# Normed activations loaded back in 128-row pieces, the first buffer in the place of Wk and Wv, and a spare block for W2's gathers

## The chip, the cores and the metric

One Trainium2 chip. The same program runs on all 8 cores; each core works on one sequence of 8192 tokens by 1024 channels, and the cores don't exchange data. The metric is the device time in microseconds of the slowest core.

## The reference

```python
x = x + attn(layernorm(x)); x = x + ffn(layernorm(x))          # per sequence, eps 1e-5
# attn: 16 heads of 64, 256 features per head
q, k, v = xn@Wq+bq, xn@Wk+bk, xn@Wv+bv
q', k' = exp(q@wq_feat), exp(k@wk_feat)
context = einsum('bnhf,bnhd->bhfd', k', v);  D_inv = 1/(q'·sum_n k' + 1e-6)
out = (q' @ context) * D_inv @ Wproj + bproj
# ffn: one of 8 experts for a whole sequence
scores = mean_n(y) @ Wr + br;  e = argmax(scores)
h = relu(y @ W1[e] + b1[e]);  out = h @ W2[e] + b2[e]           # 1024 -> 4096 -> 1024
```

Inputs and output are float32; matmul operands are bfloat16 on the chip.

## The kernel before

Everything large lives in one SBUF arena, whose bytes are used again by later stages. The program of each engine is written out by hand, in order, and engines wait for each other by semaphores only. Four stages follow one another on TensorE (PE).

**First pass of the attention** (k, v and the context, `feat_k`, `ctx_mm`, `v_mm`) and **second pass** (q, the attended values, the projection: `feat_q`, `att_mm`, `proj_mm`) walk over 128 steps each, one step for 512 tokens and two heads. In step m of the second pass SP, which issues nearly all plain transfers in one queue, issues in this order: a load of the stored transposed x (every eighth step), a transpose of attended values inside SBUF (`transpose_att`, line 286), and in even steps a store of x1 (the input of the FFN's residual, line 292), a store of normed y to the DRAM scratch `y_scr` (line 297) and a load of x (line 254). VectorE (DVE) adds the projection to x, takes the statistics and norms y; GpSimd (POOL) adds the bias to x and sums y over the tokens for the router.

**The router** comes when the last y is summed: two matmuls, a row of tiny VectorE instructions, and the chosen expert's row indices. GpSimd then gathers W1 of this expert in 16 blocks of 128 rows by 2048 (`gather_w`, line 1122; float32 in DRAM, bfloat16 in SBUF), at most four in flight.

**FFN 1** computes h in 128 units of (1024 tokens) x (256 of the hidden channels): 8 token blocks k, 16 units j in each. Each unit is a 2x2 block product with seven products in place of eight, 28 matmuls of 512 columns. It needs sums and differences of blocks of the operands: `w1_combine(j)` once for each W1 block (lines 703 to 709), and `y_combine(k, step)` in four steps for each token block (lines 718 to 727). The transposed y of token block k comes back from `y_scr` by `ldy(k)`, one transposing transfer of 1024 by 1024 values (line 363), into one of two buffers `yraw`. `ldy(0)` and `ldy(1)` stand in SP's queue straight behind the last store of y; `ldy(k+1)` stands in unit 2 of block k. In `h_sum` (line 733) and a ScalarE (ACT) instruction (line 491) h is put into one of three staging tiles `hst`, and SP stores it (line 414) to `h_scr`: store u stands in SP's queue behind everything that SP issued before, and unit u + 3 may not write its tile before store u has landed:

```python
if u >= 3:
    dve.wait_ge(s_hst[u % 3], 16 * (u // 3))      # in h_sum; ACT has the same wait
```

**FFN 2** computes the output in 32 groups of 256 tokens, again with seven products (16 matmuls each, line 1037), from h loaded back by SP (`ldh0`, `ldh1`, lines 385 and 391). The output tiles `o_t` start from x1 (`ldx1`, line 402, free to load only when all units of FFN 1 are summed and stored), to which GpSimd adds b2 (line 1146). W2's 16 blocks take the places of W1's blocks one by one: gather j waits until FFN 1 has used W1's block j for the last time (semaphore `s_p[3]`), and `w2_combine(j)` (lines 747 to 753) follows it. The first matmul of FFN 2 waits for all 16 combinations.

The buffers as bytes of a partition: Wk, Wv, Wq, Wproj at 0 to 65536, x at 65536 to 98304, xn and the attended values, transposed x, kq at 98304 to 147456. In the FFN, W1 and W2 lie at 0 to 65536, their combinations at 65536 to 114688, and the two y (later h) buffers at 114688 and 143360, 28672 bytes each.

Of the kernel before, what the change touches and what calls it, by code (L numbers as in the profile page):

```python
# [33 lines left out]
def build_program():  # L34
# [35 lines left out]

    arena = sb("arena", [128, 100352], BF16)
    wqf = sb("wqf_s", [128, FD], BF16)
# [49 lines left out]
    ysum = fv(arena, 192960, 128, 1024)  # L122
    wr8_sb = fv(arena, 0, 8, 1024)
    prod8 = fv(arena, 8192, 8, 1040)
# [4 lines left out]
    wcb = [bvw(arena, 65536 + 16384 * i, 128, 8192) for i in range(3)]  # L129
    w1s2, w1s3, w1s4 = [w.rearrange("p (j dc f) -> p j dc f", dc=4, f=128) for w in wcb]  # L130
    w2t2, w2t3, w2t4 = [w.rearrange("p (j c) -> p j c", c=512) for w in wcb]
    buf = [114688, 143360]
    yraw = [bvw(arena, o, 128, 8192).rearrange("p (dc t) -> p dc t", t=TOKP) for o in buf]
# [112 lines left out]
    def sp_prog(sp):  # L246
# [48 lines left out]
        def store_y(k):  # L295
            sp.wait_ge(s_yaff, k + 1)
            sp.dma_start(out=y_scr[k * 128:(k + 1) * 128, :], in_=ytile[k % 3]
                         ).then_inc(s_yst[k % 3], 16)

        for s in range(4):  # L300
            load_x(0, s)
# [31 lines left out]
        for m in range(NS + 15):  # L333
            if m % 8 == 0 and m // 8 + 2 < NG:
                load_xnT(m // 8 + 2)
            if 1 <= m <= NS:
                transpose_att(m - 1)
            if m % 2 == 0 and 11 < m and (m - 12) // 2 < NSUB:
                store_x1((m - 12) // 2)
            if m % 2 == 0 and 13 < m and (m - 14) // 2 < NSUB:  # L340
                store_y((m - 14) // 2)
            if m % 2 == 0 and m >= 14 and (m + 2) // 2 < NSUB:
                load_x(NG + (m + 2) // 8, ((m + 2) // 2) % 4)
            if m == 0:
                sp.wait_ge(s_kq, NS)
                sp.dma_start(out=wr8_sb, in_=wrt_d[:, :]).then_inc(s_wr, 16)

        def ldy(k):
            if k == 0:
                sp.wait_ge(s_feat, 2 * NS)  # L350
                sp.wait_ge(s_kq, 2 * NS)
            elif k == 1:
                sp.wait_ge(s_c, 2 * NS)
                sp.wait_ge(s_ys, NSUB)
                for r in range(2):
                    sp.wait_ge(s_at[r], 16 * NS // 2)
                for r in range(3):
                    sp.wait_ge(s_yst[r], 16 * ((NSUB - 1 - r) // 3 + 1))
            else:
                sp.wait_ge(s_p[3], 16 * (k - 1))  # L360
            for r in range(3):
                sp.wait_ge(s_yst[r], 16 * ((8 * k + 7 - r) // 3 + 1))
            sp.dma_start_transpose(out=yraw[k % 2], in_=y_scr[k * TOKP:(k + 1) * TOKP, :]  # L363
                                   ).then_inc(s_ldy[k % 2], 16)

        ldy(0)
        ldy(1)
        for b in range(2):
# [151 lines left out]
    def dve_prog(dve):  # L520
# [85 lines left out]
        def y_apply(k):  # L606
# [3 lines left out]
            normalize(NSUB + k, xsub(NG + k // 4, k % 4), ytile[k % 3], s_yaff)  # L610

        dve.memset(epscol[:], 1e-5).then_inc(s_ms, 1)
        dve.memset(ones_row[0:1, :], 1.0).then_inc(s_ms, 1)
# [30 lines left out]
        for m in range(NS + 14):  # L644
# [66 lines left out]

        def y_combine(k, step):
            b = k % 2
            b11, b12 = yraw[b][:, 0:4, 0:512], yraw[b][:, 0:4, 512:1024]
            b21, b22 = yraw[b][:, 4:8, 0:512], yraw[b][:, 4:8, 512:1024]
            if step == 0:
                dve.wait_ge(s_ldy[b], 16 * (k // 2 + 1))
                i_c = dve.tensor_tensor(yt3[b], b22, b12, ALU.subtract)
            elif step == 1:
                dve.wait_ge(s_ycomb, 4 * k + 1)  # L720
                i_c = dve.tensor_tensor(b12, b12, b11, ALU.subtract)
            elif step == 2:
                dve.wait_ge(s_ycomb, 4 * k + 2)
                i_c = dve.tensor_tensor(yt2[b], b22, b12, ALU.subtract)
            else:
                dve.wait_ge(s_ycomb, 4 * k + 3)
                i_c = dve.tensor_tensor(yt4[b], b21, yt2[b], ALU.subtract)
            i_c.then_inc(s_ycomb, 1)

        def h_sum(u, f, t, bank, snap, s_out):  # L730
# [11 lines left out]
        def w2_combine(j):  # L742
            b11, b12 = wblk[:, j, 0:512], wblk[:, j, 512:1024]
            b21, b22 = wblk[:, j, 1024:1536], wblk[:, j, 1536:2048]
            dve.wait_ge(s_gw2[j % 4], 16 * (j // 4 + 1))
            dve.wait_ge(s_p[3], NU1 - 15 + j)
            c3 = mark(dve.tensor_tensor(w2t3[:, j, :], b22, b12, ALU.subtract))
# [3 lines left out]
            c2 = mark(dve.tensor_tensor(w2t2[:, j, :], b22, b12, ALU.subtract))  # L751
            dve.wait_ge(s_d, c2)
            dve.tensor_tensor(w2t4[:, j, :], b21, w2t2[:, j, :], ALU.subtract  # L753
                              ).then_inc(s_w2comb, 1)
# [53 lines left out]
        h_combine(0, 0)  # L808
        for j in range(13, 16):
            w2_combine(j)  # L810
# [37 lines left out]
    def pe_prog(pe):  # L848
# [154 lines left out]
        for q in range(NU1 + 1):  # L1003
# [23 lines left out]
            if q < NU1:  # L1027
# [5 lines left out]
                group1(bX[q % 2], False, w1s3[:, j, :, :], yt3[b], s_p[7])  # L1033

        def group2(bank, first, wt, mv, done):
            for i in range(16):
                i_m = pe.matmul(bank, wt[:, i, :], mv[:, i, :], start=(first and i == 0),  # L1037
                                stop=(i == 15), skip_group_check=True)
            i_m.then_inc(done, 1)

        for q in range(NU2 + 1):
            if q < NU2:
                b = q % 2
                h4 = hraw[b]
                if q == 0:
                    pe.wait_ge(s_w2comb, 16)
                    pe.wait_ge(s_h21, NU1)
# [3 lines left out]
                if q >= 2:  # L1051
                    pe.wait_ge(s_o21, q - 1)
                group2(bX[q % 2], True, h4[:, :, 0, 0:128], wblk[:, :, 0:512], s_q[1])
# [3 lines left out]
                group2(bZ[q % 2], True, h4[:, :, 1, 0:128], wblk[:, :, 1024:1536], s_q[2])  # L1057
            if q >= 1:
# [3 lines left out]
            if q < NU2:  # L1062
                pe.wait_ge(s_oA, q + 1)
                pe.wait_ge(s_hcomb, 4 * q + 3)
                group2(bX[q % 2], False, hs2[b], w2t2, s_q[6])
            if q >= 1:
                pe.wait_ge(s_o22, u + 1)
                pe.wait_ge(s_hcomb, 4 * u + 4)
                group2(bY[u % 2], False, hs4[u % 2], wblk[:, :, 1536:2048], s_q[3])
            if q < NU2:  # L1070
                if q >= 2:
                    pe.wait_ge(s_o12, q - 1)
                group2(bY[q % 2], True, h4[:, :, 0, 128:256], wblk[:, :, 512:1024], s_q[5])
                pe.wait_ge(s_oB, q + 1)
                group2(bX[q % 2], False, hs3[b], w2t3, s_q[7])

    def pool_prog(pool):
# [42 lines left out]

        def gather_w(src, j, done):
            pool.indirect_dma_start(out=wblk[:, j, :], out_offset=None, in_=src[:, :],  # L1122
                                    in_offset=IndirectOffsetOnAxis(ap=idxw[:], axis=0),
                                    element_offset=j * 128 * 2048).then_inc(done, 16)

        gather_w(w1_d, 0, s_gw1[0])
        pool.indirect_dma_start(out=b1sel[:, :], out_offset=None, in_=b1_d[:, :],
                                in_offset=IndirectOffsetOnAxis(ap=idxb1[:], axis=0)
                                ).then_inc(s_gb1, 16)
        for j in range(1, 16):  # L1130
            if j >= 4:
                pool.wait_ge(s_gw1[j % 4], 16 * (j // 4))
            gather_w(w1_d, j, s_gw1[j % 4])
# [83 lines left out]
```

## Time and profile before

| What | Value |
|---|---|
| runs of the kernel before | 3366.34, 2929.57 and 3370.03 us; median 3366.34 us |
| the profiled execution | 2907.42 us |
| its span, slowest core (core 0) | 2905.8 us; the cores 2889.0 to 2905.8 us |
| mean granted TensorE clock | 0.983 to 0.986 of full speed |
| PE busy | 2723.1 us (94% of the span) |
| DVE, ACT, POOL busy | 1441.8, 1052.8, 486.4 us |
| bytes moved by DMA | 432.91 MB, mean 149 GB/s |

The profile is one execution. A row of a timeline gives start and duration in microseconds, engine, line of the kernel, operation, and in brackets how long the engine had been idle and what released it. SPq and POOLq are the engines that issue a DMA; the duration of an SPq row is the time of the issue (from the first to the last one's end where a row has several), not of the transfer. Rows of a timeline that merge several instructions end in their count.

### The profile page before, as it was taken

Reading aid. Unit: us, or ns where it says so; the run is one execution under the profiler, and the core shown is the slowest. Engines: PE = TensorE matmul, PEld = TensorE weight load, DVE = VectorE, ACT = ScalarE, POOL = GpSimd, SP = SyncE. Lnnn points to the kernel's source line nnn. Section 1 sums busy time; section 2 is a strip of 40 time slices with the busy share of each in tenths; the row PEclk is TensorE's granted clock in tenths of the full one; section 3 lists DMA queues with packets and bytes.
Section 4 is the critical chain, followed back from the end, with each engine's and each line's share of the span. In section 5 each row is a group of like instructions: output and inputs, shape, how many; then the busy total and the mean of one; then the engine's idle time right before and its main releaser. Section 6 shows DMA issues by size and latency. Waiting matters only on the chain.

```text
span 2905.8 us, 49798 instructions; the slowest of 8 cores (2889.0 to 2905.8 us)
## 1 busy us (share of the span) xinstructions
PE 2723.1 (94%) x16588; PEld 1267.4 (44%) x16902; DVE 1441.8 (50%) x2584; ACT 1052.8 (36%) x1538; POOL 486.4 (17%) x241
## 2 busy tenths in 40 slices
PE   3999999999999999835999999999979999999999
PEld 1444444454444444412444444444434444444444
DVE  2444444424777776743655455545643333333333
ACT  1555666566555555412444444444400000000000
POOL 0000000101455555521000000000121111111111
PEclk9999999999999999967999999999999999999999
DMA  9666544415778877797323432343855555555553
GB/s 196 165 140 142 118 108 115 113 58 119 204 201 200 200 202 192 190 134 135 113 92 116 116 116 89 116 117 99 194 164 174 174 174 174 174 174 175 174 174 129
DMA packets 353434, 432.91 MB, mean 149 GB/s; under 512 B 215180, under 2 KB 285212, under 8 KB 340900
## 3 DMA queue, kind: packets, MB, share of 16 engines
q1 hardware_dynamic: 332660, 370.31, 47.5%
q0 software_dynamic: 11312, 25.84, 5.8%
q10 hardware_dynamic: 9216, 33.56, 2.8%
q8 instruction: 144, 2.36, 0.3%
q14 instruction: 102, 0.84, 0.1%
HBM read 236.84 MB, written 167.77 MB: 139 GB/s over the span
## 4 chain that ended last, share of the span: by engine, by line
PE 88%; DMA 4%; SPq 4%; DVE 2%; issue 2%; ACT 0%; POOL 0%; DVEq 0%; ACTq 0%; POOLq 0%
PE pf L1037 23%; PE pf L999 20%; PE pkq L865 15%; PE pvp L880 7%; PE pvp L952 7%; DMA hscr<-arena 3%; PE pf L892 2%; SPq L363 2%; PE pf L904 2%; PE pc L920 2%; PE pc L935 2%; PE pvp L1037 2%; PE pkq L1037 2%; PE pvp L999 2%; PE pkq L999 2%
## 5 line engine op out<-in xcount | busy, mean ns | idle before, releaser
L999 PE MATMUL pf<-arena 128*128 128x512 bf16 x3010 | 687.2, 381 | 71.2 <-DVE arena L709 31.8
L1037 PE MATMUL pf<-arena 128*128 128x512 bf16 x3010 | 667.0, 380 | 19.2 <-DVE arena L753 12.1
L450 ACT ACTIVATE arena<-pf 128x1024 bf16<-128x1024 f32 x512 | 496.2, 1021 | 447.2 <-PE pf L892 230.5
L999 PEld LDWEIGHTS pf<-arena 128*128 128x128 bf16 x3072 | 301.3, 98 | 436.3 <-issue 79.5
L865 PE MATMUL pkq<-arena 128*128 128x512 bf16 x1899 | 458.1, 380 | 9.9 <-issue 7.7
L1037 PEld LDWEIGHTS pf<-arena 128*128 128x128 bf16 x3072 | 300.8, 98 | 380.6 <-issue 19.9
L814 DVE SCALAR_TENSOR_TENSOR arena<-pf,arena 128x512 f32<-128x512 f32 x192 | 132.8, 692 | 430.2 <-PE pf L1037 418.2
L733 DVE SCALAR_TENSOR_TENSOR arena<-pf,arena 128x512 bf16<-128x512 f32 x256 | 176.8, 691 | 276.4 <-ACT arena L503 152.2
L865 PEld LDWEIGHTS pkq<-arena 128*128 128x128 bf16 x1984 | 173.7, 98 | 253.8 <-issue 78.0
L1146 POOL TENSOR_TENSOR arena<-arena 128x1024 f32<-128x1024 f32 x64 | 149.6, 2359 | 609.1 <-DMA arena<-x1scr 609.1
L1100 POOL TENSOR_TENSOR arena<-arena 128x1024 f32<-128x1024 f32 x64 | 150.4, 2352 | 603.8 <-DMA arena<-x 603.8
L952 PE MATMUL pvp<-arena 128*128 128x512 bf16 x941 | 224.6, 380 | 6.1 <-DMA arena<-arena 3.3
L880 PE MATMUL pvp<-arena 128*128 128x512 bf16 x920 | 218.3, 379 | 2.1
L529 DVE BATCH_NORM_STATS2 stats<-arena 128x6 f32<-128x512 f32 x256 | 170.7, 688 | 52.0 <-DMA arena<-x 38.8
L503 ACT ACTIVATE arena<-pf,b1sel 128x512 f32<-128x512 f32 x128 | 88.0, 687 | 244.9 <-PE pf L999 244.9
L1106 POOL TENSOR_TENSOR arena<-arena 128x1024 f32<-128x1024 f32 x64 | 148.7, 2323 | 123.3 <-DVE arena L539 123.2
L1122 POOL DMA_INDIRECT arena<-w,idxw x32 | 31.0, 968 | 818.5 <-PE pf L999 747.3
L557 DVE TENSOR_TENSOR arena<-pvp,arena 128x512 bf16<-128x512 f32 x120 | 83.3, 694 | 157.1 <-PE pvp L880 157.1
L539 DVE TENSOR_SCALAR arena<-arena,mv,rstd 128x1024 bf16<-128x1024 f32 x128 | 154.9, 1210 | 10.7 <-ACT rstd L435 10.2
L491 ACT ACTIVATE arena<-pf,b1sel 128x512 bf16<-128x512 f32 x128 | 88.0, 687 | 137.7 <-PE pf L999 136.6
L952 PEld LDWEIGHTS pvp<-arena 128*128 128x128 bf16 x984 | 88.3, 98 | 92.7 <-issue 5.9
L573 DVE SCALAR_TENSOR_TENSOR arena<-pc,arena 128x260 f32<-128x260 f32 (+1 forms) x120 | 51.4, 428 | 148.6 <-PE pc L920 148.5
(105 smaller groups left out, 2187.8 us busy)
## 6 DMA issues: line engine op xcount, KB each, us to landing
arena<-x SPq DMA_DIRECT2D x128, 512.0 KB, 5.9
hscr<-arena SPq DMA_DIRECT2D x128, 512.0 KB, 2.9
arena<-hscr SPq DMA_DIRECT2D x64, 1024.0 KB, 6.4
x1scr<-arena SPq DMA_DIRECT2D x64, 512.0 KB, 4.4
arena<-x1scr SPq DMA_DIRECT2D x32, 1024.0 KB, 9.4
out<-arena ACTq DMA_DIRECT2D x64, 512.0 KB, 4.3
xtscr<-arena SPq DMA_DIRECT2D x16, 1024.0 KB, 7.9
arena<-xtscr SPq DMA_DIRECT2D x16, 1024.0 KB, 7.2
```

Source lines behind the costliest of these rows:

```text
L450: act.activation(kp[n % 2][par], PF[:, par * 1024:par * 1024 + 1024], AF.Exp).then_inc(s_exp, 1)
L529: return mark(dve.bn_stats(stats[k % 4][:, 6 * half:6 * half + 6], x_ap[:, half * 512:half * 512 + 512]))
L539: dve.tensor_scalar(dst, x_ap, mv[k % 4][:, 0:1], rstd[k % 4][:], ALU.subtract, ALU.mult).then_inc(done, 1)
L733: dve.scalar_tensor_tensor(hq(u, f, t), bank.rearrange("p (g t) -> p g t", t=256), 1.0, snap.rearrange("p (g t) -> p g t", t=256), ALU.mul ...
L865: i_m = pe.matmul(kq_bank(idx), w[:, dc, i * 128:(i + 1) * 128], xnT[G % 2][:, dc, :], start=(dc == 0), stop=(dc == 7))
L880: i_m = pe.matmul(vp_bank(idx), xnT[g % 2][:, dc, s * 128:(s + 1) * 128], wv_v[:, dc, half * 512:half * 512 + 512], start=(dc == 0), stop= ...
L952: i_m = pe.matmul(vp_bank(NS + p), attT[g % 2][:, dc, s * 128:(s + 1) * 128], wp_v[:, dc, half * 512:half * 512 + 512], start=(dc == 0), s ...
L999: i_m = pe.matmul(bank, wt[:, dc, :], mv[:, dc, :], start=(first and dc == 0), stop=(dc == 3), skip_group_check=True)
L1037: i_m = pe.matmul(bank, wt[:, i, :], mv[:, i, :], start=(first and i == 0), stop=(i == 15), skip_group_check=True)
L1100: pool.tensor_tensor(xsub(G, s), xsub(G, s), bprep, ALU.add).then_inc(s_xb, 1)
L1106: pool.tensor_tensor(ysum, ysum, ytile[k % 3], ALU.add).then_inc(s_ys, 1)
L1146: pool.tensor_tensor(o_t[g % 3][:, t * D:(t + 1) * D], o_t[g % 3][:, t * D:(t + 1) * D], b2rep, ALU.add).then_inc(s_b2, 1)
```

## The change

`yraw`'s first buffer moves to bytes 0 to 28672, where Wk and most of Wv lie; those two weights are last read in the first pass. W1/W2 and their combinations move up by 28672 bytes, and the arena grows by 7168 bytes for one spare W2 block with its three combinations. A W2 block j of 1 to 15 now lies where W1's block j - 1 was; block 0 lies in the spare place.

`ldy` becomes a transfer of 128 rows, `ldy(k, r)`. The eight pieces of block 0 are issued in the odd steps 33 to 47 of the second pass, those of block 1 in units 2 to 9 of block 0 of FFN 1, and so on for each block. The four steps of `y_combine(0)` are done in steps 60, 64, 68 and 72 of the second pass, the others two units later than before. W2's gather j and its combination come one unit earlier, and the first matmuls of FFN 2 wait for 14 of the 16 combinations; the two last blocks' raw weights are waited for inside the first product, the two last combinations before the product that reads them. W1's gathers from block 9 on wait for the stores of x1, whose tiles now lie there.

```diff
-    buf = [114688, 143360]
+    buf = [0, 143360]
-    wraw = bvw(arena, 0, 128, 32768)
+    wraw = bvw(arena, 28672, 128, 32768)
+    w2b = [bvw(arena, 200704, 128, 2048)] + [wblk[:, j, :] for j in range(15)]
...
+        def ldy(k, r):
+            if k == 0:
+                sp.wait_ge(s_kq, NS)
+            elif k == 1:
...
+            else:
+                sp.wait_ge(s_p[3], 16 * (k - 1))
+            sub = 8 * k + r
+            sp.wait_ge(s_yst[sub % 3], 16 * (sub // 3 + 1))
+            sp.dma_start_transpose(out=yraw[k % 2][:, :, r * 128:(r + 1) * 128],
+                                   in_=y_scr[sub * 128:(sub + 1) * 128, :]
+                                   ).then_inc(s_ldy[k % 2], 16)
...
+            if m % 2 == 1 and 33 <= m < 49:
+                ldy(0, (m - 33) // 2)
-        ldy(0)
-        ldy(1)
...
-            if j == 2 and k >= 1 and k + 1 < NTP:
-                ldy(k + 1)
+            if 2 <= j < 10 and k + 1 < NTP:
+                ldy(k + 1, j - 2)
...
+            if m in (60, 64, 68, 72):
+                y_combine(0, (m - 60) // 4)
...
         w1_combine(0)
-        for step in range(4):
-            y_combine(0, step)
...
-                if k + 1 < NTP and 9 <= j < 13:
-                    y_combine(k + 1, j - 9)
-            if q >= NU1 - 13 and q < NU1:
-                w2_combine(q - (NU1 - 13))
+                if k + 1 < NTP and 11 <= j < 15:
+                    y_combine(k + 1, j - 11)
+            if q >= NU1 - 14 and q < NU1:
+                w2_combine(q - (NU1 - 14))
...
+                if done is s_q[1] and i >= 14 and not seen_w2:
+                    pe.wait_ge(s_gw2[i % 4], 64)
...
-                    pe.wait_ge(s_w2comb, 16)
+                    pe.wait_ge(s_w2comb, 14)
...
+            if j == 9:
+                for b in range(2):
+                    for s in range(4):
+                        pool.wait_ge(s_x1st[b][s], 16 * (NG // 2))
...
-            pool.wait_ge(s_p[3], NU1 - 15 + j)
-            gather_w(w2_d, j, s_gw2[j % 4])
+            if j >= 1:
+                pool.wait_ge(s_p[3], NU1 - 16 + j)
+            gather_w(w2_d, j, w2b[j], s_gw2[j % 4])
```

## Rows read from the trace of the kernel before

**Rows 1.** The page's 40 slices: busy tenths of PE, granted clock.
```profile
PE   3999999999999999835999999999979999999999
PEclk9999999999999999967999999999999999999999
```
**Rows 2.** What PE waited for, 1240 to 1370 us: total, times, longest.
```profile
PE pf L999 <- DVE arena L709: 31.8, 3, 25.9
PE pf L999 <- DVE arena L727: 30.4, 1, 30.4
```
**Rows 3.** Timeline from the router on: transposing loads, gathers, first combinations, first matmuls, first stores.
```profile
1246.87 65.85 SPq L363 DMA_TRANSPOSE arena<-yscr  x2
...
1260.64 1.04 POOL L1122 DMA_INDIRECT arena<-w,idxw  x1 [0.85 <-POOL idxb L1118]
...
1281.42 0.42 DVE L703 TENSOR_TENSOR arena<-arena 128x512 bf16<-128x512 bf16 x1 [22.21 <-DMA arena<-w,idxw]
...
1287.34 1.23 DVE L727 TENSOR_TENSOR arena<-arena 128x2048 bf16<-128x2048 bf16 x1
...
1288.71 1.87 PE L999 MATMUL pf<-arena 128*128 128x512 bf16 x4 [30.41 <-DVE arena L727]
...
1296.48 1.03 PE L999 MATMUL pvp<-arena 128*128 128x512 bf16 x4
...
1302.52 1.03 PE L999 MATMUL pkq<-arena 128*128 128x512 bf16 x4
...
1313.27 81.99 SPq L414 DMA_DIRECT2D hscr<-arena  x10
```
**Rows 4.** Timeline further on: gathers going on, h_sum released by stores, steady pace again.
```profile
1325.97 0.94 POOL L1122 DMA_INDIRECT arena<-w,idxw  x1 [34.81 <-DMA arena<-w,idxw]
...
1346.74 0.94 POOL L1122 DMA_INDIRECT arena<-w,idxw  x1 [1.99 <-DMA arena<-w,idxw]
1347.15 0.69 DVE L733 SCALAR_TENSOR_TENSOR arena<-pkq,arena 128x512 bf16<-128x512 f32 x1 [5.95 <-DMA hscr<-arena]
...
1358.70 0.69 DVE L733 SCALAR_TENSOR_TENSOR arena<-pvp,arena 128x512 bf16<-128x512 f32 x1 [6.82 <-DMA hscr<-arena]
...
1364.05 1.15 PE L999 MATMUL pkq<-arena 128*128 128x512 bf16 x3 [0.22 <-issue]
```
**Rows 5.** The eight transposing loads from y_scr (line 363): issue time, time to landing.
```profile
L363 SPq DMA_TRANSPOSE arena<-yscr x8: 8417/8574/53864, 1246.9 to 1925.9; - x8
DMA to landing us min/median/max: 10.5/10.9/66.6
```
**Rows 6.** The page's DMA issues: count, KB each, median us to landing.
```profile
hscr<-arena SPq DMA_DIRECT2D x128, 512.0 KB, 2.9
```
**Rows 7.** Busy by stretch: PE, PEld, DVE, ACT, POOL, clock, DMA share, GB/s.
```profile
796.00:870.00 74.00, 73.41 (x568) 33.78 (x578) 55.52 (x97) 43.75 (x65) 36.40 (x16) 1.00 0.78 200
1290.00:1325.00 35.00, 23.66 (x100) 9.99 (x100) 11.86 (x27) 10.31 (x15) 0.95 (x1) 0.84 1.24 81
1340.00:1365.00 25.00, 18.78 (x62) 7.25 (x63) 9.64 (x23) 6.18 (x9) 3.78 (x4) 0.78 0.76 187
```
**Rows 8.** What VectorE waited for in the second pass, 796 to 870 us.
```profile
DVE den L581 <- PE pc L935: 6.6, 9, 1.0
DVE arena L599 <- PE pvp L952: 4.7, 11, 0.5
```
**Rows 9.** Timeline of the end of FFN 1 and the start of FFN 2.
```profile
2079.45 0.69 DVE L733 SCALAR_TENSOR_TENSOR arena<-pvp,arena 128x512 bf16<-128x512 f32 x1 [7.20 <-DMA hscr<-arena]
...
2084.62 5.30 PE L999 MATMUL pf<-arena 128*128 128x512 bf16 x16 [4.58 <-DVE arena L733]
...
2119.56 0.43 DVE L747 TENSOR_TENSOR arena<-arena 128x512 bf16<-128x512 bf16 x1 [2.69 <-DMA arena<-w,idxw]
```
**Rows 10.** The chain of waits, 2100 to 2140 us: start, duration, what.
```profile
2112.01 8.43 DMA hscr<-arena
...
2120.56 4.78 DMA arena<-x1scr
```

More of the change, by code:

```diff
@@ L69, in sem @@
         return ctx.enter_context(nc.semaphore(name))
-    arena = sb("arena", [128, 100352], BF16)
+    arena = sb("arena", [128, 103936], BF16)
     wqf = sb("wqf_s", [128, FD], BF16)
@@ L122, in build_program @@
     ysum = fv(arena, 192960, 128, 1024)
-    wr8_sb = fv(arena, 0, 8, 1024)
-    prod8 = fv(arena, 8192, 8, 1040)
-    wraw = bvw(arena, 0, 128, 32768)
+    wr8_sb = fv(arena, 28672, 8, 1024)
+    prod8 = fv(arena, 32768, 8, 1040)
+    wraw = bvw(arena, 28672, 128, 32768)
     wblk = wraw.rearrange("p (j x) -> p j x", x=2048)
     w1b = wraw.rearrange("p (j dc f) -> p j dc f", dc=8, f=256)
-    wcb = [bvw(arena, 65536 + 16384 * i, 128, 8192) for i in range(3)]
+    wcb = [bvw(arena, 94208 + 16384 * i, 128, 8192) for i in range(3)]
     w1s2, w1s3, w1s4 = [w.rearrange("p (j dc f) -> p j dc f", dc=4, f=128) for w in wcb]
-    w2t2, w2t3, w2t4 = [w.rearrange("p (j c) -> p j c", c=512) for w in wcb]
-    buf = [114688, 143360]
+    w2b = [bvw(arena, 200704, 128, 2048)] + [wblk[:, j, :] for j in range(15)]
+    w2t2, w2t3, w2t4 = [[bvw(arena, 204800 + 1024 * i, 128, 512)]
+                        + [w[:, 512 * j:512 * j + 512] for j in range(15)]
+                        for i, w in enumerate(wcb)]
+    w2q11, w2q12, w2q21, w2q22 = [[w[:, c:c + 512] for w in w2b]
+                                  for c in (0, 512, 1024, 1536)]
+    buf = [0, 143360]
     yraw = [bvw(arena, o, 128, 8192).rearrange("p (dc t) -> p dc t", t=TOKP) for o in buf]
@@ L298, in store_y @@
                          ).then_inc(s_yst[k % 3], 16)
+        def ldy(k, r):
+            if k == 0:
+                sp.wait_ge(s_kq, NS)
+            elif k == 1:
+                sp.wait_ge(s_c, 2 * NS)
+                sp.wait_ge(s_ys, NSUB)
+                for a in range(2):
+                    sp.wait_ge(s_at[a], 16 * NS // 2)
+                for a in range(3):
+                    sp.wait_ge(s_yst[a], 16 * ((NSUB - 1 - a) // 3 + 1))
+            else:
[5 more added lines that the diff above has]
+                                   ).then_inc(s_ldy[k % 2], 16)
         for s in range(4):
@@ L344, in sp_prog @@
             if m == 0:
-                sp.wait_ge(s_kq, NS)
+                sp.wait_ge(s_vp, NS)
                 sp.dma_start(out=wr8_sb, in_=wrt_d[:, :]).then_inc(s_wr, 16)
[L348 to L364, printed above, removed]
-        ldy(0)
-        ldy(1)
+            if m % 2 == 1 and 33 <= m < 49:
+                ldy(0, (m - 33) // 2)
         for b in range(2):
@@ L610, in y_apply, with y_combine @@
             normalize(NSUB + k, xsub(NG + k // 4, k % 4), ytile[k % 3], s_yaff)
+        def y_combine(k, step):
+            b = k % 2
+            b11, b12 = yraw[b][:, 0:4, 0:512], yraw[b][:, 0:4, 512:1024]
+            b21, b22 = yraw[b][:, 4:8, 0:512], yraw[b][:, 4:8, 512:1024]
+            if step == 0:
+                dve.wait_ge(s_ldy[b], 128 * (k // 2 + 1))
+                i_c = dve.tensor_tensor(yt3[b], b22, b12, ALU.subtract)
+            elif step == 1:
+                dve.wait_ge(s_ycomb, 4 * k + 1)
+                i_c = dve.tensor_tensor(b12, b12, b11, ALU.subtract)
+            elif step == 2:
+                dve.wait_ge(s_ycomb, 4 * k + 2)
+                i_c = dve.tensor_tensor(yt2[b], b22, b12, ALU.subtract)
+            else:
+                dve.wait_ge(s_ycomb, 4 * k + 3)
+                i_c = dve.tensor_tensor(yt4[b], b21, yt2[b], ALU.subtract)
+            i_c.then_inc(s_ycomb, 1)
         dve.memset(epscol[:], 1e-5).then_inc(s_ms, 1)
@@ L710, in w1_combine @@
                               ).then_inc(s_wcomb, 1)
[L712 to L728, printed above, removed]
         def h_sum(u, f, t, bank, snap, s_out):
@@ L750, in w2_combine @@
             dve.wait_ge(s_d, c1)
[L751 removed]
+            c2 = mark(dve.tensor_tensor(w2t2[j], b22, b12, ALU.subtract))
             dve.wait_ge(s_d, c2)
[L753 removed]
+            dve.tensor_tensor(w2t4[j], b21, w2t2[j], ALU.subtract
                               ).then_inc(s_w2comb, 1)
@@ L808, in dve_prog @@
         h_combine(0, 0)
-        for j in range(13, 16):
+        for j in range(14, 16):
             w2_combine(j)
@@ L1033, in pe_prog @@
                 group1(bX[q % 2], False, w1s3[:, j, :, :], yt3[b], s_p[7])
+        seen_w2 = []
         def group2(bank, first, wt, mv, done):
             for i in range(16):
-                i_m = pe.matmul(bank, wt[:, i, :], mv[:, i, :], start=(first and i == 0),
+                if done is s_q[1] and i >= 14 and not seen_w2:
+                    pe.wait_ge(s_gw2[i % 4], 64)
+                i_m = pe.matmul(bank, wt[:, i, :], mv[i], start=(first and i == 0),
                                 stop=(i == 15), skip_group_check=True)
@@ L1052, in pe_prog @@
                     pe.wait_ge(s_o21, q - 1)
-                group2(bX[q % 2], True, h4[:, :, 0, 0:128], wblk[:, :, 0:512], s_q[1])
+                group2(bX[q % 2], True, h4[:, :, 0, 0:128], w2q11, s_q[1])
+                seen_w2.append(q)
                 pe.wait_ge(s_ldh1[b], 16 * (q // 2 + 1))
@@ L1064, in pe_prog @@
                 pe.wait_ge(s_hcomb, 4 * q + 3)
+                if q == 0:
+                    pe.wait_ge(s_w2comb, 16)
                 group2(bX[q % 2], False, hs2[b], w2t2, s_q[6])
@@ L1119, in pool_prog, with gather_w @@
         pool.wait_ge(s_idx, 4)
-        def gather_w(src, j, done):
-            pool.indirect_dma_start(out=wblk[:, j, :], out_offset=None, in_=src[:, :],
+        def gather_w(src, j, dst, done):
+            pool.indirect_dma_start(out=dst, out_offset=None, in_=src[:, :],
                                     in_offset=IndirectOffsetOnAxis(ap=idxw[:], axis=0),
                                     element_offset=j * 128 * 2048).then_inc(done, 16)
-        gather_w(w1_d, 0, s_gw1[0])
+        gather_w(w1_d, 0, wblk[:, 0, :], s_gw1[0])
         pool.indirect_dma_start(out=b1sel[:, :], out_offset=None, in_=b1_d[:, :],
```

16 lines of the change are left out of this document (8 added, 8 removed).

## The prediction

> **What bounds the kernel now.** I read the page's slices first: PE is at nine tenths in nearly all of them, and the granted clock is at full speed; only slices 17 and 18 fall to 3 and 5 (counting from 0, 72.6 us each), with a clock of 6 and 7 tenths, and a weaker dent stands ten slices on [rows 1]. So the change can win only at the seams: attention to FFN 1, and FFN 1 to FFN 2. PE's own waits at the first seam name the two largest: 30.4 us for `y_combine`'s last step and 31.8 us for `w1_combine`, in three waits [rows 2]. The timeline says what stands behind them [rows 3, 4]. SP issues the two transposing loads from 1246.87 to 1312.7 us. Gather 0, issued at 1260.64, lands 20.8 us later; `w1_combine(0)` and the four `y_combine` steps follow, and PE starts at 1288.71. Store 0 of h, due some 13 us after that start, leaves only at 1313.27, since SP is still issuing `ldy(1)`. Unit 3's `h_sum` waits for it, and PE stands. It is back at its steady pace in unit 6, whose second product begins at 1364.05; units cost 6.04 us each (1302.52 - 1296.48).
>
> The same load costs SP 8.4 us and lands in 10.5 us elsewhere; here one took 53.9 us of issue and 66.6 us to land [rows 5]. From 1290 to 1325 us the DMA share is full but only 81 GB/s pass [rows 7], and no gather is issued for 34.8 us [rows 4]. Transposing loads and gathers hinder each other.
>
> **The change, part by part.** I count from the first matmul of FFN 1 to unit 6.
>
> *Start of FFN 1.* With both loads gone from this place gather 0 is alone but for its three followers. Its landing is bounded by 20.8 us (with the loads beside it) and by 2.97 us, the interval of gathers in steady flow (20.77 us from 1325.97 to 1346.74 in seven steps, four in flight, so 11.9 us for one) [rows 3, 4]. I take 8 us, nearest to the flow with the queue still empty: landed at 1268.6. Then `w1_combine(0)` alone: 7.3 us from 1281.42 to 1288.71 less four `y_combine` steps at 1.33 us each (the last takes 1.23 us, and 0.1 us lies between) leave 2.0. PE starts at 1270.7, **18.0 us earlier**.
>
> *The stall at units 3 to 6.* Unit 6's second product began 13.8 us (1302.52 - 1288.71) plus four units of 6.04 after the start when nothing stalls: 38.0 us. It took 75.3. So 37.3 us were lost, and all would come back if the stores landed in time: ideal gain so far 55.3 us. But stores are slow while gathers flow: stores landed at 1347.15 and 1358.70, 11.5 us apart [rows 4], and 15 more gathers from 1268.6 at 2.97 us last until 1313. Store 0 (issued at 1283.7) lands at about 1295, store 1 at 1306. `h_sum` of units 3 and 4 wants them at 21.2 us after the start, 1291.9, and 6 us later. PE forgives some lateness: a wait of 7.20 us in `h_sum` cost it 4.58 [rows 9], so 2.6 us are free. Losses: about 0 and 5 us. Then the first piece of `ldy(1)` is ahead of store 2 in the same queue. Half the bytes of a store at the store's pace is 5.5 us; a share of 53.9 us is 6.7. With it store 2 is late by some 8 us, cost 6, as the gathers end at about 1316. Afterwards a piece is 1.3 us of transfer (10.5/8 [rows 5]) and nothing is late. Two restarts at the low clock cost some 3 us: 25 us with three restarts had a clock of 0.78 [rows 7], which is 5.5 us for three. Together 14 us of the 37.3 remain. **Sum of this seam: 18.0 + 37.3 - 14 = 41 us.** Bounds: 55 us with nothing left of the stall; about 10 us if pieces and gathers keep starving each other (below).
>
> *ldy(0) in the second pass.* SP issues eight transposes more, of 1.05 us each (8.4/8 [rows 5]; at worst 53.9/8 = 6.7), one in a pair of steps of 9.2 us (74 us are 16 steps) in which SP is busy for half; the next transpose of attended values in its queue waits for VectorE anyway. The transfer takes 1.3 of the 2.0 us that the rings have free in a pair (share 0.78 [rows 7]). Hidden, 0 us, as long as the rings have room; without it, the third rival.
>
> *y_combine(0) in the second pass.* Four steps of 1.23 us on VectorE in even steps, where its waits for PE come to 11.3 us in eight pairs, 1.4 us each [rows 8]. Up to 1 us may show in a few; I take 1 us, between 0 and 5.
>
> *Later blocks.* Six whole loads become 48 pieces. Each stands ahead of a store that has 8 us of room (issued 13 us after its unit, wanted after 21.2) and needs 2.9 us [rows 6]: nothing. The same bytes pass. `y_combine` two units later still ends one unit before it is needed; the wait that is added is the same semaphore with all eight pieces, landed two units earlier.
>
> *FFN 2's start.* W2's last gather comes one unit or less earlier, and PE may do the first two products sooner. But the chain there goes through the last store (8.43 us), the load of x1 (4.78 us) and GpSimd [rows 10], not through the gather, whose landing released `w2_combine(15)` at 2119.56 [rows 9]. With the gather out of the way the last store should take nearer to 3 than 8.4 us, at most 5 us less; PE idles in another place and restarts slow. I take **3 us**, between 0 and 5.
>
> *Waits that are added.* GpSimd's for x1 before gather 9: behind it queue seven gathers, but x1's stores stand in SP's queue ahead of the load of 1246.87 us [rows 3] and have landed long before. Nothing.
>
> **Sum:** 41 + 3 - 1 = 43 us. From the profiled execution's 2907.42 us that gives **2864 us**. That execution lies 459 us under the median of the three runs shown (3366.34) and 22 us under the lowest (2929.57); my numbers are on its level.
>
> A rule speaks against the cut. The Trainium skill (DMA: Bandwidth & Descriptors, Rules for kernel authors) says to coalesce many small transfers into one large one and to prefer 1 MiB or more each. Here a whole load is 2 MB and a piece 256 KB. By that rule the pieces would take longer in all than the load did. The rows at hand give 10.5 us for the load, hidden under the stage, so the rule's loss has no place to show except in the crowded 50 us of the first seam, where it would push toward the second rival.
>
> **The rivals.**
>
> 1. *Nothing is left of the stall.* If stores are slow not for the gathers but for the load, all 55 us come back, and 5 at the second seam: 2847 us. For it: the 34 us without a gather. Against: the stores of 1347.15 and 1358.70 were slow with no load in flight [rows 4].
>
> 2. *Starvation goes on.* From the first piece (1290) on, gathers pass at 8.8 us each (four in 35 us) and the stores' queue at 39 GB/s (2 MB in 53.9 us), so 20 us for a store and a piece; a unit then takes 20 us, until the last gather at 1356. Stores 2 and 3 land at 1326 and 1346, PE catches its pace in unit 7 at 1359, against 1370: 10 to 14 us gained. 2895 us. The skill's page (section Queues, rings and completion order) has each DMA engine take turns between queues packet by packet, which would let small transposed packets lose against large gathered ones in any arrangement. For it stand the 81 GB/s; against it, the pieces come apart in time.
>
> 3. *Slower: the second pass has no room.* If a piece holds all rings more than the 2.0 us free in a pair, attended values come late to the projection, eight times. It decides from 7.4 us on, where 8 x 5.4 eats the 43. An eighth of the worst landing, 66.6/8 = 8.3 us, gives 8 x 6.3 = 50 us: 2914 us. Against it: 1.3 us elsewhere, and no gathers in that stage.
>
> 4. *Gather 0 is slow by itself.* Four gathers and the small one of b1 start together; if it lands 20.8 us after its issue all the same, PE starts at 1283.4, 12.7 us later than I say, but more gathers are then done when stores begin: 2876 us.
>
> **How the numbers follow.** Forecast 0.58, rival 1 0.14, rival 2 0.14, rival 3 0.04, rival 4 0.10. The range goes from rival 1's time less a microsecond, 2846, to 2907, the time of no gain, which takes in rival 2 with some loss in the second pass. It leaves rival 3 out. A measurement here tells about 2%, 58 us, from no change. Only rival 1 with a better second seam crosses it (under 2849): faster 0.09. Slower by 58 us would need rival 3 at 13 us a piece and more: 0.02. Same: 0.89.
>
> **What would show it.** Right: PE's first wait at the seam falls from 30.4 to some 12 us; `h_sum` waits for stores by 3 to 10 us in units 3 to 5, with the gathers in flight; unit 6 begins near 1323. Second pass: PE's share and the pairs of 9.2 us as before. Second seam: the last store under 6 us. Wrong: gather 0 landing later than 1275, stores slow after the last gather, or steps of the second pass longer than 4.6 us where the pieces are issued.

## The result and the profile after

The changed kernel takes 2894.67 us as a median of 11 runs, the kernel before 2919.55 us over 11 runs; the ratio is 0.9928, 95% interval 0.991 to 0.9947, so it is faster by 0.7%, some 21 us, which is less than the 2% from which on the prediction would have called it a change. Some executions of most kernels here, 3366.34 us among them, have the cores of a die (0 to 3 or 4 to 7) at a lower clock and last much longer; all ratios leave them out, where too few others are left I give none, and of the run with plain loads, where cores 0 to 3 had the lower clock, I use cores 4 to 7. The forecast was 2864 us, 43 us less than the profiled execution of the kernel before. The profiled execution of the changed kernel lasts 2893.57 us, its slowest core (core 7) 2892.0 us.

The page's slices (busy tenths of PE, granted clock), to be held against [rows 1]:

```profile
PE   3999999999999999957999999999889999999999
PEclk9999999999999999988999999999999999999999
```

The first dent went from 3 and 5 to 5 and 7. It is not gone, and the second seam, one slice at 7 before, now shows two at 8 (slices 28 and 29). What PE waited for on core 7 from 1200 to 1420 us (total, times, longest), the answer to [rows 2]:

```profile
PE pf L1004 <- DVE arena L734: 35.1, 5, 10.4
```

`y_combine`'s wait of 30.4 us is gone, `w1_combine`'s 31.8 us in three waits are 35.1 us in five. One of the five, 10.4 us, is the first W1 block and one is 0.3 us long; the other three (9.8, 6.1 and 8.4 us) are `h_sum`, which stands ahead of `w1_combine` in VectorE's queue and waits for a store. The timeline of core 7, the answer to [rows 3, 4]:

```profile
1263.70 1.02 POOL L1134 DMA_INDIRECT arena<-w,idxw  x1 [0.84 <-POOL idxb L1130]
...
1269.53 0.42 DVE L728 TENSOR_TENSOR arena<-arena 128x512 bf16<-128x512 bf16 x1 [7.24 <-DMA arena<-w,idxw]
...
1271.79 1.86 PE L1004 MATMUL pf<-arena 128*128 128x512 bf16 x4 [10.42 <-DVE arena L734]
...
1284.90 6.44 SPq L419 DMA_DIRECT2D hscr<-arena  x2
...
1291.79 20.70 SPq L319 DMA_TRANSPOSE arena<-yscr  x1
...
1303.54 0.69 DVE L740 SCALAR_TENSOR_TENSOR arena<-pvp,arena 128x512 bf16<-128x512 f32 x1 [10.97 <-DMA hscr<-arena]
...
1314.41 16.79 SPq L319 DMA_TRANSPOSE arena<-yscr  x1
...
1317.26 0.69 DVE L740 SCALAR_TENSOR_TENSOR arena<-pkq,arena 128x512 bf16<-128x512 f32 x1 [9.05 <-DMA hscr<-arena]
...
1332.25 1.37 SPq L319 DMA_TRANSPOSE arena<-yscr  x1
1333.24 0.69 DVE L740 SCALAR_TENSOR_TENSOR arena<-pvp,arena 128x512 bf16<-128x512 f32 x1 [11.33 <-DMA hscr<-arena]
```

Gather 0 lands 5.8 us after its issue (20.8 before). Then `h_sum` waits for a store three times in a row, 9 to 11 us each. Stores 0, 1 and 2 take 18.6, 26.2 and 20.5 us from issue to landing. Two pieces of `ldy(1)` are issued in 20.7 and 16.8 us, and once the gathers have landed the same piece takes 1.4 us.

**All cores, not one.** The slowest core of one execution turned out to be a poor witness. The table therefore takes from each core's timeline when the second product of units 1, 8 and 112 begins and when FFN 1's last product ends. "Stall" is unit 1 to unit 8 beyond the 42.3 us of seven undisturbed units; "middle" is unit 8 to unit 112 beyond 628.5 us; "last 15" is unit 112 to the end of FFN 1 (99 us undisturbed). Means over the eight cores, us:

| Kernel | router's transposition at | first FFN product behind it | stall | middle | last 15 | last product to end | span |
|---|---|---|---|---|---|---|---|
| before | 1254.8 | 33.5 | 21.2 | 0.0 | 109.9 | 798.1 | 2896.1 |
| changed | 1257.7 | 14.0 | 27.4 | 0.0 | 113.0 | 795.8 | 2886.5 |

The start of FFN 1 gave 19.5 us; the attention took 2.9 us of it, the stall 6.2, the last units 3.1; FFN 2's start gave 2.3. Together 9.6 us for a mean core. These are one execution each. In 35 other executions of the kernel before, which stand in the ratios of the experiments, the mean core's span lay between 2887 and 2910 us, so a few microseconds between two such means are not firm. That the stall was longer after the change than before is one of these; that none of it came back is firm, since four more kernels with unpaced gathers and the spare block, below, show 24 to 27 us.

The metric is the slowest of eight, and there the change also helps by evening out: before, the stall was 10.0 us on core 3 and 37.5 us on core 0, after it was 24.2 to 29.5 us on all. The span of the slowest core was on average 13 to 16 us above that of the mean core in the three sets of executions that make up the 35, and 6.1 us above it in the eight of the changed kernel that the ratio uses.

### The profile page after: what moved, and what is told of

It is laid out like the page before. It is cut to its first block, busy times and chain, and to the rows that moved or that the text cites. A ratio compares the mean times of both kernels' runs of the same rounds, so it can differ in the third digit from the quotient of the medians.

```text
span 2892.0 us, 50314 instructions; the slowest of 8 cores (2880.2 to 2892.0 us)
## 1 busy us (share of the span) xinstructions
PE 2745.1 (95%) x16902; PEld 1266.9 (44%) x16902; DVE 1438.6 (50%) x2584; ACT 1052.4 (36%) x1538; POOL 492.9 (17%) x241
## 4 chain that ended last, share of the span: by engine, by line
PE 89%; DMA 4%; DVE 2%; SPq 2%; issue 1%; POOL 0%; ACT 0%; DVEq 0%; ACTq 0%; POOLq 0%
PE pf L1046 23%; PE pf L1004 20%; PE pkq L870 15%; PE pvp L885 7%; PE pvp L957 6%; DMA hscr<-arena 3%; PE pf L897 2%; PE pc L925 2%; PE pf L909 2%; PE pc L940 2%; PE pvp L1046 2%; PE pkq L1046 2%; PE pkq L1004 2%; PE pvp L1004 2%; DMA arena<-arena 1%
## 5 line engine op out<-in xcount | busy, mean ns | idle before, releaser
L1004 PE MATMUL pf<-arena 128*128 128x512 bf16 x3072 | 692.1, 382 | 49.7 <-DVE arena L734 35.1
L870 PE MATMUL pkq<-arena 128*128 128x512 bf16 x1984 | 471.0, 380 | 0.2 <-ACT arena L446 0.2
L1163 POOL TENSOR_TENSOR arena<-arena 128x1024 f32<-128x1024 f32 x64 | 149.1, 2351 | 616.0 <-DMA arena<-x1scr 616.0
L1112 POOL TENSOR_TENSOR arena<-arena 128x1024 f32<-128x1024 f32 x64 | 151.6, 2370 | 597.7 <-DMA arena<-x 597.7
L957 PE MATMUL pvp<-arena 128*128 128x512 bf16 x984 | 232.2, 379 | 5.9 <-DMA arena<-arena 5.2
L885 PE MATMUL pvp<-arena 128*128 128x512 bf16 x960 | 226.8, 379 | 0.0
L1118 POOL TENSOR_TENSOR arena<-arena 128x1024 f32<-128x1024 f32 x64 | 154.4, 2412 | 122.2 <-DVE arena L544 122.1
L544 DVE TENSOR_SCALAR arena<-arena,mv,rstd 128x1024 bf16<-128x1024 f32 x128 | 150.1, 1173 | 11.2 <-ACT rstd L440 10.8
```

Source lines behind the costliest of these rows:

```text
L544: dve.tensor_scalar(dst, x_ap, mv[k % 4][:, 0:1], rstd[k % 4][:], ALU.subtract, ALU.mult).then_inc(done, 1)
L870: i_m = pe.matmul(kq_bank(idx), w[:, dc, i * 128:(i + 1) * 128], xnT[G % 2][:, dc, :], start=(dc == 0), stop=(dc == 7))
L885: i_m = pe.matmul(vp_bank(idx), xnT[g % 2][:, dc, s * 128:(s + 1) * 128], wv_v[:, dc, half * 512:half * 512 + 512], start=(dc == 0), stop= ...
L957: i_m = pe.matmul(vp_bank(NS + p), attT[g % 2][:, dc, s * 128:(s + 1) * 128], wp_v[:, dc, half * 512:half * 512 + 512], start=(dc == 0), s ...
L1004: i_m = pe.matmul(bank, wt[:, dc, :], mv[:, dc, :], start=(first and dc == 0), stop=(dc == 3), skip_group_check=True)
L1112: pool.tensor_tensor(xsub(G, s), xsub(G, s), bprep, ALU.add).then_inc(s_xb, 1)
```

## The experiments

Theory A: what hinders at the seam is the transposing load beside the gathers. Theory B: any store or load in SP's queue is slow as long as W1's gathers flow.

### ldy(1) after the gathers

```diff
-            if 2 <= j < 10 and k + 1 < NTP:
+            if k == 0 and 7 <= j < 11:
+                ldy(1, 2 * (j - 7))
+                ldy(1, 2 * (j - 7) + 1)
+            if k >= 1 and 2 <= j < 10 and k + 1 < NTP:
                 ldy(k + 1, j - 2)
```

> The changed kernel with the eight pieces of ldy(1) moved from units 2 to 9 to units 7 to 10 (two a unit), when W1's gathers have landed. Measure: the stall, that is the time from the second product of unit 1 to that of unit 8 beyond 42.3 us, mean of the cores (21.2 us before, 27.4 us changed). Theory A (a transposing piece beside gathers is what holds the queue, 17 to 21 us each): the stall falls to 5 to 12 us, the time to about 2875 us, ratio to before about 0.986. Theory B (stores are slow beside the gathers by themselves, the pieces only take their place in line): the stall stays at 20 us or more, ratio 0.991 to 0.993.

The stall was 24.2 us (20.5 to 26.3), the middle took 0.1 to 1.5 us more, the mean span was 2883.2 us; there is no ratio. Core 4's stores of h from 1270 to 1330 us (issue min/median/max in ns, then us to landing):

```profile
L422 SPq DMA_DIRECT2D hscr<-arena x4: 360/368/377, 1287.8 to 1324.2; - x4
DMA to landing us min/median/max: 9.4/18.6/21.8
```

No transposing load was issued in that stretch, and a store of 512 KB still took 18.6 us. Theory A is out as the main cause; the pieces cost about 3 us of the stall (27.4 less 24.2).

### Plain loads in place of transposing ones

In the changed kernel, block 1's pieces became `sp.dma_start` of the same 256 KB; token block 1 is computed from values that are not transposed.

> The changed kernel with the eight pieces of ldy(1) as plain loads of the same bytes in the same places; token block 1 of the FFN is then computed from values that are not transposed. Theory A (it is the transposing that cannot stand beside gathers): each piece is issued in under 3 us and the stall is 8 to 16 us. Theory B (bytes in the queue beside gathers, of any kind): issue of 10 to 20 us for a piece and a stall of 25 us or more, as in the changed kernel.

Cores 4 to 7: stall 24.5 to 26.7 us. SP's issues on core 5, the plain piece on line 320 and the store on line 425:

```profile
1286.61 0.67 SPq L320 DMA_DIRECT2D arena<-yscr  x1
1302.77 4.48 SPq L425 DMA_DIRECT2D hscr<-arena  x1
1307.70 9.31 SPq L320 DMA_DIRECT2D arena<-yscr  x1
1317.16 5.45 SPq L425 DMA_DIRECT2D hscr<-arena  x1
1323.06 0.55 SPq L320 DMA_DIRECT2D arena<-yscr  x1
```

Neither theory's numbers are met whole. The stall is theory B's. While gathers flowed the first plain piece was issued in 0.7 us and the second in 9.0 to 9.7 us (0.55 us after the gathers), the transposing ones of the changed kernel in 20.6 to 22.3 and 11.2 to 17.0 us. So the transposing piece holds SP longer, but it isn't needed for the stall, and the first piece landed equally late in both kernels: 35 to 37 us after its issue as a plain load, 34 to 40 us as a transposing one.

### One part alone: ldy(0) early, ldy(1) whole behind the last y

```diff
+        sp.dma_start_transpose(out=yraw[1], in_=y_scr[TOKP:2 * TOKP, :]
+                               ).then_inc(s_ldy[1], 16)     # behind the last store of y
...
-            if 2 <= j < 10 and k + 1 < NTP:
+            if k >= 1 and 2 <= j < 10 and k + 1 < NTP:
...
```

> One part alone: ldy(0) in pieces in the second pass as changed, but ldy(1) whole and straight behind the last store of y, as before. If it was ldy(1) that kept gather 0 from landing: gather 0 lands 15 to 21 us after its issue, PE's first FFN matmul comes 28 to 30 us after the router's transposition (33.5 before, 14.0 changed; only y_combine's 5 us are saved) and the stall is about 21 us; ratio to before 0.996 to 1.0. If ldy(0) was the one in the way: the first matmul 14 to 17 us after the router's transposition, ratio 0.991 to 0.994.

The first product came 14.3 us behind the router's transposition, as expected if `ldy(0)` was in the way. The stall was 26.7 us, the mean span 2885.9 us (2886.5 for the changed kernel). The ratio of 0.9887 (0.9846 to 0.9928) is lower than either expectation; its interval just reaches the 0.9928 of the changed kernel. The load of block 1 on core 5:

```profile
L379 SPq DMA_TRANSPOSE arena<-yscr x1: 11591/11591/11591, 1257.3 to 1257.3; - x1
DMA to landing us min/median/max: 15.2/15.2/15.2
```

It was issued in 11.6 us and landed 15.2 us after its start, at 1272.5; on the other cores 9.8 to 13.7 us. With `ldy(0)` out of the way the second load fits, or nearly, into the 12 us between its issue and that of gather 0. It was the second of two loads that met the gathers. So the gain of the first matmul comes from moving `ldy(0)` (with some 1 us from `y_combine(0)`, see its own run below); cutting `ldy(1)` and moving it into FFN 1 is worth nothing here.

### Without the spare W2 block

W2's gathers, combinations and the wait for 16 as before, the rest as changed.

> The changed kernel without the spare W2 block: gathers and combinations of W2 one unit later and the first product of FFN 2 waiting for all 16, as before. My account of FFN 2's start (the gather is not in its chain, only the last store is helped): from the last product of FFN 1 to the end 798 us in place of 795.8, everything before it the same, ratio 0.0005 to 0.001 above that of the changed kernel (0.9928). Rival: gathers one unit earlier meet the loads of h in unit 120 worse and made the stall at unit 124 longer (last 15 units 113.0 us against 109.9 before): then these units take 110 us again and the ratio is equal or lower than 0.9928.

From the last product of FFN 1 to the end 798.7 us (795.8 with the block): my 3 us for FFN 2's start stand. So does their account by the last store of h: from its issue to that of the load of x1 behind it passed 8.8 us before, 5.3 us with the block and 8.3 us without (means of the cores; my sign was under 6 us). But the ratio was 0.9921 (0.9893 to 0.9949), not above, and the mean span 2884.6 us, 1.9 us *shorter*. The last 15 units were 112.0 us, so the rival's place was wrong too. The loss sits where neither looked: the stall was 22.6 us in place of 27.4. With a spare block W2's gather 0 has nothing to wait for and goes out straight behind W1's (on core 7 at 1311.52), a seventeenth megabyte while stores stand in line. It is the only difference between the two kernels at this seam, and store 2, which is in flight then, landed in 11.7 to 15.5 us without it and 16.9 to 20.5 us with it.

### W1's gathers paced by TensorE

```diff
                 pool.wait_ge(s_gw1[j % 4], 16 * (j // 4))
+                pool.wait_ge(s_p[1], j - 3)
```

> The changed kernel with W1's gathers paced: gather j (from 4 on) also waits until TensorE has done the first product of unit j - 4, so one gather a unit instead of one every 3 us. If stores wait for the gathers' share of the DMA engines (theory B, left by the run with the late pieces, where the stall was still 24.2 us): the stall between units 1 and 8 falls from 27.4 to under 8 us, ratio 0.985 to 0.988. Rival: what is slow is the first store or the pieces of ldy(1) in SP's queue, whoever else is on the rings: the stall stays over 15 us.

The stall fell to 4.9 us as a mean (0.0 on two cores). Theory B holds. But the ratio was 0.9931 (0.9892 to 0.9971), not the 0.985 to 0.988 expected, because a new loss stood in the middle, 2.9 to 32.1 us by core, 13.7 as a mean. SP's issues on core 2, where it was largest:

```profile
1331.59 0.38 SPq L419 DMA_DIRECT2D hscr<-arena  x1
1332.42 16.62 SPq L319 DMA_TRANSPOSE arena<-yscr  x1
1349.19 3.54 SPq L419 DMA_DIRECT2D hscr<-arena  x1
1353.17 16.71 SPq L319 DMA_TRANSPOSE arena<-yscr  x1
```

With gathers spread over the first twelve units and more, all eight pieces of `ldy(1)` meet them, and some take 17 us of issue; the store behind them is late. Mean span 2872.1 us, slowest core 2893.9 us.

The Trainium skill (DMA: Bandwidth & Descriptors, Queues, rings and completion order) says that each DMA engine switches between the queues that have work, packet by packet. By that rule a store gives up a turn on each engine as long as gathers are pending there, whatever their number; the traces agree as far as the first half goes: 2.9 us for a store alone, 18 to 28 us for stores 0 and 1 beside gathers of which four are always pending. The next run bears on the second half.

### At most two gathers in flight

> The changed kernel with at most two W1 gathers in flight in place of four. If a store has to take turns with gathers on each DMA engine while any is pending: gathers still come every 3 to 3.5 us and the stall stays at 20 to 28 us. If it is the depth of the gathers' queue that delays a store: the stall falls to 15 us or less.

Stall 12.5 us (8.6 to 21.4), middle 12.1 us more: the loss was spread, mean span 2878.7 us, in the one execution there is. Stores landed in 10 to 14 us (medians by core). So depth does matter, and half of the depth was about half of the delay. The expectation that gathers would still come every 3 to 3.5 us failed too: from gather 4 to gather 15 they came every 5 to 6 us, against 3.2 to 3.7 us at four in flight, so part of the gain may be that fewer bytes pass beside a store. Which of the two it is stays open. The mean span was 8 us shorter than the changed kernel's.

### The first loads of h in pieces

```diff
-            if u == NU1 - 8:
-                ldh0(0)
-                ldh1(0)
+            if NU1 - 14 <= u < NU1 - 6:          # units 114 to 121
+                c = u - (NU1 - 14)
...
+                sp.dma_start(out=hhalf[0][c // 4][:, 1024 * (c % 4):1024 * (c % 4) + 1024],
+                             in_=h_scr[0, :, 1024 * c:1024 * c + 1024]
+                             ).then_inc((s_ldh0 if c < 4 else s_ldh1)[0], 16)
```

> The changed kernel with the first loads of h (two of 1 MB, in unit 120, straight ahead of a store) cut into eight pieces of 256 KB, one in each of units 114 to 121. If these 2 MB ahead of a store, beside the W2 gathers, cause the stall at unit 124 (12 to 15 us on every core): from unit 112's second product to the end of FFN 1 100 to 103 us in place of 113.0, ratio 0.988 to 0.990. Rival: the gathers alone make the stores late there: 110 us or more, ratio 0.992 to 0.994.

The place this is about, in the changed kernel, core 7, the answer to [rows 9]:

```profile
2063.89 0.69 DVE L740 SCALAR_TENSOR_TENSOR arena<-pvp,arena 128x512 bf16<-128x512 f32 x1 [14.90 <-DMA hscr<-arena]
...
2068.69 6.37 PE L1004 MATMUL pf<-arena 128*128 128x512 bf16 x16 [12.08 <-DVE arena L740]
```

With the pieces the last 15 units took 105.0 us in place of 113.0, the mean span fell to 2876.5 us, the ratio was 0.992 (0.9891 to 0.9948). The longest wait of `h_sum` for a store there was 3.6 to 7.3 us by core, in place of 12.7 to 14.9; on core 0:

```profile
2029.84 0.69 DVE L745 SCALAR_TENSOR_TENSOR arena<-pvp,arena 128x512 bf16<-128x512 f32 x1 [4.78 <-DMA hscr<-arena]
```

The 105.0 us lie between the two expectations (100 to 103, and 110 or more): 2 MB ahead of one store are 8 of the 14 us beyond 99, and 6 are left. The ratio's interval holds both expectations. The Trainium skill's rule to coalesce many small transfers (same page, Rules for kernel authors), which I had weighed against the change, does not hold at this place by the measurement: 2 MB in eight parts, one in each of eight units, cost 8 us less than in two at once. The run changes the size and the place of the loads together and does not tell them apart.

### y_combine(0) in VectorE's wait for gather 0

> The changed kernel with the four steps of y_combine(0) taken out of the second pass and done where VectorE waits for gather 0 (7.2 us of idle time there, the steps need 5.3). If they are what made the router come 2.9 us later (mean of the cores, 1254.8 before, 1257.7 changed): the router's transposition at about 1255, the first FFN matmul still 14 us behind it, ratio 0.0005 to 0.001 lower. Rival: the pieces of ldy(0) in the second pass do it, or the difference is one of executions: the router stays at 1257 or later.

Router at 1255.9, first product 15.0 us behind it, mean span 2884.6 us, ratio 0.9975 (0.9935 to 1.0016). Between the two expectations, and the ratio the other way: not settled. The first product comes 1 us later behind the transposition than in the changed kernel. Over the kernels that load `ldy(0)` in the second pass the router's transposition is at 1254.8 to 1258.7, in the two that don't at 1254.8 and 1252.7.

### Paced, with ldy(1) whole; and with h in pieces too

> The same without the pieces of h: ldy(1) whole behind the last y, gathers paced. In the paced run with pieces a new loss of 3 to 32 us stood between units 8 and 16. If it comes from transposing pieces that meet gathers (some issued in 6 to 17 us in place of 1.3): the loss there is under 1 us on all cores and the ratio 0.979 to 0.983. Rival: W1 blocks come too late by the pacing itself: the loss stays at 3 us or more on most cores.

> The changed kernel with three edits together: ldy(1) whole and straight behind the last store of y (it had landed before the first W1 gather in the run that did so), W1's gathers paced by TensorE, and the first loads of h in eight pieces. If the three losses are separate (stores beside unpaced gathers 22 us, pieces of ldy(1) beside gathers after unit 8, 2 MB of h ahead of a store 8 us): stall between units 1 and 8 under 5 us, units 8 to 112 within 1 us of 628.5, last 15 units 105 us; mean span 2856 us, ratio 0.976 to 0.980. Rival: one stall takes another's place, ratio 0.985 or more.

| Kernel | router's transposition at | first FFN product behind it | stall | middle | last 15 | last product to end | span |
|---|---|---|---|---|---|---|---|
| paced, ldy(1) whole | 1254.8 | 14.1 | 0.0 | 2.3 | 111.7 | 794.9 | 2856.4 |
| the same, h in pieces | 1257.0 | 14.5 | 0.0 | 1.4 | 99.6 | 795.7 | 2846.9 |

The first has no ratio (its shortest two runs were 2861.35 and 2862.91 us). The second runs in 2853.43 us as a median of 6, ratio **0.981** (0.9765 to 0.9854), 55 us under the kernel before; 0.976 to 0.980 was expected. It is faster than the kernel before, though the interval does not say whether by 2%, and faster than the changed kernel, whose interval (0.991 to 0.9947) lies apart. Its slices and its stores of h on core 3, 1270 to 1330 us:

```profile
PE   3999999999999999959999999999989999999999
```

```profile
L432 SPq DMA_DIRECT2D hscr<-arena x9: 359/360/382, 1279.0 to 1327.4; - x9
DMA to landing us min/median/max: 2.9/2.9/2.9
```

In the first of the two kernels the loss after unit 8 is 1 to 6 us, not under 1 as expected; it stands at units 13 and 14, and on core 6 `h_sum` waited 4.69 us for a store there. W1's last gather, b2's and W2's unpaced gather 0 go out together at that point. That they are the cause was not tried.

### The kernel before, only paced

> The kernel before with W1's gathers paced and nothing else. If the stall of the kernel before is also one of stores beside gathers (as opposed to its load of 65.8 us of issue): its stall between units 1 and 8, 21.2 us as a mean, falls under 10 us while the first matmul stays 25 to 34 us behind the router's transposition. Rival: stores 0 and 1 wait for SP to finish issuing ldy(1), whatever the gathers do: 12 us or more remain.

The stall went from 21.2 us to 0.0 on all eight cores, the first product stayed 30.5 us behind the router's transposition (33.5 before), the mean span was 2871.3 us and the one time 2880.81 us. PE's one long wait on core 5 (total, times, longest), and SP's issues there:

```profile
PE pf L999 <- DVE arena L727: 35.2, 1, 35.2
```

```profile
1244.94 46.87 SPq L363 DMA_TRANSPOSE arena<-yscr  x2
1304.83 36.69 SPq L414 DMA_DIRECT2D hscr<-arena  x7
```

SP is free at 1291.8, so store 0 at 1304.83 isn't held by the load any more; with only the first four gathers beside it, `ldy(1)` was issued in 10 to 35 us by core, in place of 11 to 54, and landed 22 to 37 us after its start, in place of 31 to 67. Ten executions of the kernel before that were timed beside it had a mean core of 2887 to 2899 us, 2891.7 as a mean, and took 2900 to 2931 us. So one added wait on GpSimd, in the old layout, gave a mean core some 20 us in its one execution, and it took 20 us less than the shortest of the ten; the whole change gave 9.6 us on a mean core and 21 us in time.

## Why the prediction was wrong

The direction was right, and so was the chain at the start of FFN 1, but 43 us were forecast and 21 measured (13.8 us between the two profiled executions, 9.6 us on a mean core). Between the slowest cores, 0 before and 7 after, the first product came 16.9 us earlier, the stall was 8.0 us shorter, the last 15 units took 10.4 us more and the rest 0.7 us more. By its steps:

**Start of FFN 1**: 18.0 us forecast. Measured 19.5 us from the router to the first product, 16.6 us in absolute time. Gather 0 landed in 5.8 us on core 7, I had taken 8. Right. Rival 4, a gather slow by itself, is out.

**The stall: this is the step that failed.** I let 23.3 of 37.3 us come back. Between the slowest cores 8.0 us did, and as a mean over the cores none: 21.2 us before, 27.4 after. Two sizes were wrong. First the base: 37.3 us was core 0's, the slowest core of that execution, whose stall at unit 3 was 26.9 us against 7.3 to 18.1 us elsewhere; over all eight cores 21 us were to be had, not 37. Second, the store beside gathers: I took the 11.5 us between two landings late in the gathers' run; stores 0, 1 and 2 took 18.6, 26.2 and 20.5 us from issue to landing on core 7, and the two pieces behind the first stores 20.6 to 22.3 and 11.2 to 17.0 us of SP's issue, not 5.5. The trace of the kernel before had larger figures too (66.6 us for `ldy(1)`, 15 to 32 us for the first stores of cores 4 to 7), which I put down to `ldy(1)` or did not read, while moving the stores earlier put *more* of them beside the gathers. Rival 1 is out by the run with late pieces. Rival 2 (starvation) had the place, and it was right that stores starve, but not that gathers do: they were to pass at 8.8 us each until 1356, and passed at 3.2 to 3.7 us, the last of W1 issued by 1313. That its 2895 us meet the measured time is luck, since it starts from the base that was too long and leaves out the last units.

**ldy(0) in the second pass**: costed at nothing (a piece took SP 1.2 to 2.3 us and landed in 3 to 8 us); **y_combine(0)** there at 1 us. The router came 2.9 us later as a mean, and which of them does it is open. Rival 3 is out: there was no loss of its size.

**Later blocks**: forecast at nothing, measured at nothing; the middle is 0.0 us before and after.

**FFN 2's start**: 3 us forecast, 2.3 to 2.9 us measured. Right. But two things beside it weren't in the sum: the stall at unit 124 (11 us before, 14 after), which I had read on core 0 alone, where it was half as long, and W2's gather 0, which lost its wait and cost about 5 us at the first seam. I went through the waits that the change adds and not through the one that it removes.

**Waits added**: GpSimd's for x1 cost nothing, as said.

## What to carry to other kernels

When a bulk transfer runs ahead as fast as the queue lets it, and stores that gate the compute stand beside it, pace the bulk by its consumer before moving anything else: one wait for the matmuls' semaphore took the whole stall away and was worth about as much as the new layout. List what each removed wait lets loose, as well as what each added wait holds. And size a stall over all cores: the slowest core of one execution is chosen for being extreme.

## What the runs showed of the hardware

The issue of a DMA can hold SP's queue many times longer beside other traffic: a transposing piece of 256 KB takes SP 1.4 us alone, and 11 to 22 us while row gathers of 1 MB flow; a plain piece of the same bytes 0.55 us alone, and beside gathers 0.7 us for the first and 9 to 10 us for the second. A store of 512 KB lands in 2.9 us alone, in 10 to 14 us (medians) beside two gathers in flight; beside four, stores 0 and 1 take 18 to 28 us. Gathers four deep pay little for it: 3.2 to 3.7 us each in the changed kernel, against 2.97 us late in their run before. They did pay beside the transposing load of 2 MB: none was issued for 34.8 us on core 0 [rows 4]. That load, which had needed 31 to 67 us beside them by core, lands in 10 to 15 us when it has the 12 us before them to itself.
